# One interleaved list for the drain, the expert tiles and the last pass of a routed network

## The chip, the cores and the metric

One core of one Trainium2 chip. The time is the device time of one execution in microseconds (us); of several runs the median is given. A profile is one further execution, taken with the hardware profiler.

## The reference

16 images of 384 x 384 x 3 are cut into 24 x 24 patches and go through a tokenizer (patch projection, layer norm, feed-forward, attention in windows of 64, feed-forward). With a class row put before each image's 576 tokens, one layer follows:

```python
h = h + _L0_attn_ref(_layernorm(h, axis=-1), ...)   # two minGRU scans along the sequence
h = h + _L0_ffn_ref(_layernorm(h, axis=-1), ...)
# in _L0_ffn_ref: E = 6 experts, TOP_K = 2, D = H = 256
expert_logits = jax.nn.softmax(rh @ router_w2 + router_b2, axis=-1)
top_w, top_i = jax.lax.top_k(expert_logits, TOP_K)
routing_weights = jax.nn.softmax(top_w, axis=-1)
h1 = jax.nn.relu(jnp.einsum('bsd,edh->bseh', features, expert_w1) + expert_b1)
h2 = jax.nn.relu(jnp.einsum('bseh,ehf->bsef', h1, expert_w2) + expert_b2)
expert_out = jnp.einsum('bsef,efo->bseo', h2, expert_w3) + expert_b3
sel = jnp.take_along_axis(expert_out, top_i[:, :, :, None], axis=2)
combined = jnp.sum(sel * routing_weights[..., None], axis=2)
```

All is float32. The kernel multiplies with float16 pairs (high and low part, three matmuls for a product) and runs only the two chosen experts of a row.

## The kernel before

9216 tokens are 24 tiles of N = 384, numbered 1 to 24; tile 0 is the 16 class rows. Each engine runs its own program; semaphores order them. The program is a sequence of blocks. At the end of a block all engines wait for each other.

**Block 1** splits tokenizer and layer weights into float16 pairs. **Block 2** is the loop. `ORDER` is a list of stages written out by hand, `entries()` repeats it for all tiles, and each engine walks that same list and does its part of each entry in that order. A stage that fills a PSUM bank takes the next of eight banks in turn (`rounds`), and PE waits until the bank's last user has been read. The layer's stages of a tile are `mean1`, `var1`, `rstd1` (norm), `gru0`, `split0`, `gru1`, `mixed` (residual sum into `hin`, stored to `residual_dram` by SP), `mean2`, `var2`, `rstd2`, `router1`, `router2`, `rows` (transposed back, one row per token), `rank` (each row's slot at its experts) and `scatter0`, `scatter1`: POOL writes each row with its weight and number to `sorted_rows` by indirect DMA (L564). The last 35 entries have no tokenizer work left: the **drain**, tiles 22 to 24 (and with them the router of the last ones).

**Block 3, experts.** `sorted_rows` now holds each expert's rows one after the other. DVE computes from the counts in `base` the tables of JOBS = 78 jobs (L1307 to L1337): a job is 256 rows of one expert, with its first row (`row_i`), expert (`expert_i`) and biases (`job_b`). A job beyond the last one reads null rows. Six parts of expert weights are loaded through `staged` (three buffers), copied to `weh` by ACT (L1268) and split into `wel` by DVE (L1340). POOL pads the end of each expert's rows (L1191). Then the jobs run, software-pipelined in the order of `expert_entries()`:

```python
for it in range(-EXPERT_AHEAD, JOBS + EXPERT_LAG3):
    for stage, j in (("first", it), ("turn", it + EXPERT_AHEAD), ("second", it - EXPERT_LAG2), ("third", it - EXPERT_LAG3)):
```

SP loads a job's rows into `xs` (L1158, ring of four) and, each third job, 384 KB of `residual_dram` into `eres`, which holds all 9216 tokens at the end (L1162). `turn` transposes the rows (PE L1221, ACT copy to `xt`; DVE takes `goes_to` and `eshare` from the rows, L1358), `first` and `second` are product, ReLU and split (ACT `eh_h` L1280, DVE `efull` L1366 and `eh_l` L1370), `third` is product with bias, scaled by ACT into `ey` (two buffers, L1288), and POOL writes the two halves of `ey` to `chosen_rows` at the rows' numbers (L1198). ACT waits before `ey` until the writes of job j-2 have landed.

**Block 4, last pass.** The 9216 tokens are 32 halves (288 tokens, half an image). Per half SP loads both expert rows of each token into `yt` (576 KB, two buffers, L1394), POOL adds the two into `ys` (L1437), PE transposes them (L1427), DVE adds the residual from `eres` (L1454), and SP stores 288 KB of `out` (L1406, L1408). The class rows go the same way once (`yc`, L1417, L1442).

Of the kernel before, what the change touches and what calls it, by code (L numbers as in the profile page):

```python
# [54 lines left out]
QUARTER = 96  # L55
assert PATCHES % (6 * QUARTER) == 0 and N * 3 == PATCHES * 2

# [80 lines left out]
def groups():  # L138

    for stage, k, lo, hi in entries():  # L140
        if stage in GROUPS:
            for n in range(lo, hi):
                yield stage, k, n
        elif stage in ("gru0", "gru1"):
            yield stage + "_gate", k, lo
            yield stage + "_hid", k, lo
        elif stage == "rows":
            for j, _, _ in pieces(k):
                yield stage, k, j
        elif stage not in ("split0", "mixed", "scatter0", "scatter1"):  # L150
            yield stage, k, 0
# [61 lines left out]
EXPERT_LAG2, EXPERT_LAG3, EXPERT_AHEAD = 1, 2, 1  # L213
XS_RING, SMALL_RING = 4, 5


def expert_entries():

    for it in range(-EXPERT_AHEAD, JOBS + EXPERT_LAG3):
        for stage, j in (("first", it), ("turn", it + EXPERT_AHEAD), ("second", it - EXPERT_LAG2), ("third", it - EXPERT_LAG3)):  # L220
            if 0 <= j < JOBS:
                yield stage, j


def build_program(nc, patches, pos, wa, wb, cols, b3, ident, out):
# [4 lines left out]
    with ExitStack() as whole:  # L230
# [14 lines left out]
        S = {n: sem(n) for n in (*SIGNALS, "halfway")}  # L245

# [26 lines left out]
        plan, filled = rounds(groups(), 8)  # L273
        plan_full, _ = rounds([g for g in groups() if g[0] in FULL_USERS], RING)
        plan_square, _ = rounds([(s, k, 0) for s, k, _, _ in entries() if s in ("mean1", "mean2")], 1)


        with ExitStack() as ctx:
            wah, wal = sb(ctx, "wah", [P, WA_COLS], F16), sb(ctx, "wal", [P, WA_COLS], F16)
            wbh, wbl = sb(ctx, "wbh", [P, WB["expert1"]], F16), sb(ctx, "wbl", [P, WB["expert1"]], F16)  # L280
            table = sb(ctx, "table", [P, POSITIONS, M * N])
            raw = sb(ctx, "raw", [P, KP * N])
            pat_h, pat_l = sb(ctx, "pat_h", [P, KP * N], F16), sb(ctx, "pat_l", [P, KP * N], F16)
            z = sb(ctx, "z", [P, M, N])
            res = sb(ctx, "res", [P, CH, M, N])
            vexp_h = sb(ctx, "vexp_h", [P, CH, WINDOWS * 4, 2 * HD], F16)
            vexp_l = sb(ctx, "vexp_l", [P, CH, WINDOWS * 4, 2 * HD], F16)
            qk_bias = sb(ctx, "qk_bias", [P, 2 * M])
# [9 lines left out]
            half_c = sb(ctx, "half_c", [P, 1])  # L298
            raw_loaded, cls_in = sem("raw_loaded"), sem("cls_in")


            with ExitStack() as first:
                wraw = sb(first, "wraw", [P, 2, M * HF])
                qk_two = sb(first, "qk_two", [P, 2, 2 * M])
                wmean = sb(first, "wmean", [P, KP])
                parts = [(wah, wal, wa, a, a, size) for a, size in WA_PARTS]
                parts += [(wbh, wbl, wb, a, a, min(M * HF, WB["expert1"] - a)) for a in range(0, WB["expert1"], M * HF)]
                consts_loaded, consts_made, table_loaded = sem("consts_loaded"), sem("consts_made"), sem("table_loaded")

                def by_head(x, f):  # L310

                    return x.rearrange("p (a g f x) -> p a g f x", g=QUADS, f=2, x=HD)[:, :, :, f, :]

                def by_parity(x, f):

                    return x.rearrange("p (a f g x) -> p a f g x", g=QUADS, f=2, x=HD)[:, :, f, :, :]

                part_loaded = [sem("part_loaded%d" % n) for n in range(2)]
                part_hi, part_lo, centered, bias_mean, bias_centered = (
                    sem(n) for n in ("part_hi", "part_lo", "centered", "bias_mean", "bias_centered"))  # L320
                block = first.enter_context(nc.Block())

                @block.sync
                def _(sp):
                    for n, (_, _, src, a, _, size) in enumerate(parts):
                        if n >= 2:
                            sp.wait_ge(part_lo, n - 1)
                        sp.dma_start(wraw[:, n % 2, 0:size], src[:, a:a + size]).then_inc(part_loaded[n % 2], 16)
                        if n == 0:
                            for src, dst in ((cols, col[:, :]), (ident, idf[:, :])):  # L330
                                sp.dma_start(dst, src).then_inc(consts_loaded, 16)
                        elif n == 1:
                            sp.dma_start(raw[:, :], patches[0]).then_inc(raw_loaded, 16)
                            for j in range(POSITIONS):
                                sp.dma_start(table[:, j, :], pos[j]).then_inc(table_loaded, 16)
                            for g in range(QUADS):
                                for f in range(2):
                                    r = (2 * g + f) % 4 * HD
                                    sp.dma_start(qk_two[g * HD:(g + 1) * HD, f, :], cols[r:r + HD, BC["qkv"]:BC["qkv"] + 2 * M]
                                                 ).then_inc(table_loaded, 16)  # L340

                @block.tensor
                def _(pe):

                    pe.wait_ge(consts_made, 1)
                    pe.wait_ge(consts_loaded, 32)
                    pe.matmul(bank[0][:, 0:M], ones[:, :], col[:, BC["conv"]:BC["conv"] + M], start=True, stop=True
                              ).then_inc(bias_mean, 1)

                @block.scalar  # L350
                def _(act):
                    for n, (hi, _, _, _, a, size) in enumerate(parts):
                        if n == 0:
                            act.wait_ge(centered, 2)
                        else:
                            act.wait_ge(part_loaded[n % 2], 16 * (n // 2 + 1))
                        if n == QKV_PART:
                            for f in range(2):
                                w = act.activation(by_parity(hi[:, a:a + size], f), by_head(wraw[:, n % 2, 0:size], f), ACT.Copy, scale=WS)
                            w.then_inc(part_hi, 1)  # L360
                            continue
                        act.activation(hi[:, a:a + size], wraw[:, n % 2, 0:size], ACT.Copy, scale=WS).then_inc(part_hi, 1)

                @block.vector
                def _(dve):
# [7 lines left out]
                    for m in range(M):  # L373
                        if m == 0:
                            dve.wait_ge(bias_mean, 1)
                        else:
                            dve.wait_ge(bias_centered, m)
# [1134 lines left out]
```

## Time and profile before

| | |
|---|---|
| median of 3 runs | 2584.09 us (2579.69 to 2586.33) |
| the profiled execution, whole | 2582.43 us |
| its span, first to last instruction | 2580.7 us |
| granted clock, mean | 0.912 |
| PE busy | 2147.6 us (83%) |
| DVE busy | 1743.8 us (68%) |
| ACT busy | 1386.1 us (54%) |
| POOL busy | 968.0 us (38%) |
| moved by DMA | 152.43 MB |

Engines: PE multiplies matrices (its weight loads are PEld), DVE and ACT work on rows of 128 partitions, POOL is the general engine and issues indirect DMAs, SP issues the other DMAs. The clock is PE's, as a share of full speed. An engine's busy share is an average over stages that have different limits, so the stages are looked at one by one.

### The profile page before, as it was taken

Reading aid. Unit: us, or ns where it says so; the run is one execution under the profiler, and the core shown is the slowest. Engines: PE = TensorE matmul, PEld = TensorE weight load, DVE = VectorE, ACT = ScalarE, POOL = GpSimd, SP = SyncE. Lnnn points to the kernel's source line nnn. Section 1 sums busy time; section 2 is a strip of 40 time slices with the busy share of each in tenths; the row PEclk is TensorE's granted clock in tenths of the full one; section 3 lists DMA queues with packets and bytes.
Section 4 is the critical chain, followed back from the end, with each engine's and each line's share of the span. In section 5 each row is a group of like instructions: output and inputs, shape, how many; then the busy total and the mean of one; then the engine's idle time right before and its main releaser. Section 6 shows DMA issues by size and latency. Waiting matters only on the chain. (4 is left out here: it accounts for less than half of the span.)

```text
span 2580.7 us, 54617 instructions
## 1 busy us (share of the span) xinstructions
PE 2147.6 (83%) x20464; PEld 1464.7 (57%) x20464; DVE 1743.8 (68%) x3841; ACT 1386.1 (54%) x2556; POOL 968.0 (38%) x930
## 2 busy tenths in 40 slices
PE   2989797997979989798897989979874199999933
PEld 1656565665656656565565656656543177777722
DVE  3658769587685867858688695876854566666523
ACT  2556555555555555555565555555543266666600
POOL 4133333433334343433433334333233433433444
PEclk9999898998989989899898999989896599999955
DMA  4000101001010010100101010010001444444288
GB/s 154 2 23 23 38 25 39 32 20 38 25 45 26 20 38 25 47 24 20 38 30 46 25 38 32 20 38 7 26 7 37 157 127 132 136 135 129 93 215 230
DMA packets 75014, 152.43 MB, mean 59 GB/s; under 512 B 9292, under 2 KB 50552, under 8 KB 71304
## 3 DMA queue, kind: packets, MB, share of 16 engines
q1 hardware_dynamic: 59720, 107.83, 13.6%
q0 software_dynamic: 15040, 41.11, 4.6%
q8 instruction: 173, 2.83, 0.5%
q14 instruction: 81, 0.66, 0.1%
HBM read 88.39 MB, written 60.51 MB: 58 GB/s over the span
## 5 line engine op out<-in xcount | busy, mean ns | idle before, releaser
L256 PE MATMUL bank<-x_h,wah 128*128 128x384 f16 x1056 | 355.1, 336 | 1.0 <-DVE x_l L860 1.0
L257 PE MATMUL bank<-x_l,wah 128*128 128x384 f16 x1056 | 354.6, 336 | 0.0
L258 PE MATMUL bank<-x_h,wal 128*128 128x384 f16 x1056 | 353.7, 335 | 0.0
L511 POOL TENSOR_TENSOR hid_l<-full,hid_h 128x384 f16<-128x384 f32 x192 | 180.6, 941 | 357.4 <-ACT hid_h L758 357.4
L256 PE MATMUL bank<-hid_h,wah 128*128 128x384 f16 x768 | 258.7, 337 | 19.4 <-issue 18.7
L257 PE MATMUL bank<-hid_l,wah 128*128 128x384 f16 x768 | 259.2, 338 | 0.0
L258 PE MATMUL bank<-hid_h,wal 128*128 128x384 f16 x768 | 258.5, 337 | 0.0
L1198 POOL DMA_INDIRECT chosen_rows<-ey,goes_to x156 | 155.4, 996 | 255.0 <-DVE eshare L1359 193.5
L756 ACT ACTIVATE full<-bank,col 128x384 f32<-128x384 f32 x384 | 218.5, 585 | 54.9 <-PE bank L258 53.1
L858 DVE CAST hid_h<-full 128x384 f16<-128x384 f32 x192 | 123.7, 644 | 168.1 <-ACT full L756 166.2
L502 POOL TENSOR_TENSOR pat_l<-raw,pat_h 128x2304 f16<-128x2304 f32 x24 | 109.2, 4551 | 224.3 <-ACT pat_h L751 223.2
L564 POOL DMA_INDIRECT sorted_rows<-rows,slot x146 | 146.3, 1002 | 51.0 <-issue 26.5
L1280 ACT ACTIVATE eh_h<-bank,job_b 128x256 f16<-128x256 f32 x312 | 130.7, 470 | 42.3 <-PE bank L258 37.9
L764 ACT ACTIVATE full<-bank,col 128x384 f32<-128x384 f32 x144 | 82.0, 580 | 131.1 <-PE bank L258 130.8
L256 PEld LDWEIGHTS bank<-x_h,wah 128*128 128x128 f16 x1056 | 110.9, 105 | 69.0 <-issue 8.6
L258 PEld LDWEIGHTS bank<-x_h,wal 128*128 128x128 f16 x1056 | 106.1, 100 | 74.1 <-issue 9.1
L534 POOL TENSOR_TENSOR lsq<-lsq 128x384 f32<-128x384 f32 (+1 forms) x50 | 48.2, 964 | 262.1 <-ACT lsq L802 262.1
L1366 DVE TENSOR_SCALAR efull<-bank,job_b 128x256 f32<-128x256 f32 x312 | 136.0, 477 | 12.9 <-ACT eh_h L1280 12.3
L257 PEld LDWEIGHTS bank<-x_l,wah 128*128 128x128 f16 x1056 | 105.7, 100 | 65.0 <-issue 7.8
L977 DVE SCALAR_TENSOR_TENSOR cand<-soft,cand 128x384 f32<-128x384 f32 (+1 forms) x100 | 53.3, 533 | 129.7 <-ACT cand L824 129.4
L673 PE MATMUL bank<-half,ones 128*128 128x384 f32 (+1 forms) x100 | 52.9, 616 | 101.4 <-POOL half L532 101.4
L802 ACT ACTIVATE lsq<-lz 128x768 f32<-128x768 f32 (+1 forms) x50 | 40.9, 818 | 170.8 <-DVE lz L955 140.8
(281 smaller groups left out, 6576.5 us busy)
## 6 DMA issues: line engine op xcount, KB each, us to landing
raw<-patches SPq DMA_DIRECT2D x24, 1152.0 KB, 5.2
xs<-sorted_rows SPq DMA_DIRECT2D x78, 258.0 KB, 2.8
yt<-chosen_rows SPq DMA_DIRECT2D x32, 576.0 KB, 5.3
residual_dram<-hin SPq DMA_DIRECT2D x24, 384.0 KB, 2.8
eres<-residual_dram SPq DMA_DIRECT2D x24, 384.0 KB
out<-ob SPq DMA_DIRECT2D x16, 289.0 KB, 4.8
staged<-layer_weights SPq DMA_DIRECT2D x6, 768.0 KB, 6.2
out<-ob SPq DMA_DIRECT2D x16, 288.0 KB, 4.9
```

The lines of the kernel that those rows point to most:

```text
L256: pe.matmul(o, wh, xh, start=(k == 0), stop=False)
L257: pe.matmul(o, wh, xl, start=False, stop=False)
L258: mm = pe.matmul(o, wl, xh, start=False, stop=(k == len(terms) - 1))
L502: pool.tensor_tensor(pat_l[:, :], raw[:, :], pat_h[:, :], ALU.subtract).then_inc(S["raw_lo"], 1)
L511: pool.tensor_tensor(hid_l[:, k % CH, m, :], full[:, plan_full[stage, k, m][0], :], hid_h[:, k % CH, m, :], ALU.subtract).then_inc(S[stage ...
L564: pool.indirect_dma_start(sorted_rows, bass.IndirectOffsetOnAxis(ap=slot[0:q, k % 2, c, j:j + 1], axis=0), rows[0:q, j, :], None).then_inc ...
L756: a = act.activation(f, o[:, 0:N], ACT.Gelu_apprx_tanh, bias=bias(col, "ff1", m), scale=INV)
L764: act.activation(f, o[:, 0:N], ACT.Identity, bias=bias(col, "proj" if stage == "proj" else "ff2", m), scale=INV).then_inc(S[stage + "_out" ...
L858: dve.tensor_copy(high, src).then_inc(S[hi_name], 1)
L1198: pool.indirect_dma_start(chosen, bass.IndirectOffsetOnAxis(ap=goes_to[:, j % SMALL_RING, h:h + 1], axis=0), y[:, j % 2, h, :], None).then ...
L1280: a = act.activation(h_h[g][:, j % 2, m, :], o[:, m * SLOTS:(m + 1) * SLOTS], ACT.Relu, bias=job_b[:, g, m, j:j + 1], scale=INV)
L1366: d = dve.tensor_scalar(full[g][:, j % 2, m, :], o[:, m * SLOTS:(m + 1) * SLOTS], job_b64[:, g, m, j:j + 1], 0.0, ALU.add, ALU.max)
```

## The change

Block 2 ends behind its last tokenizer entry (`MAIN`). One block then runs one list, `tail_entries()`, made of the drain (re-ordered by hand, `DRAIN`), the jobs, and the last pass. All engines walk it.

- The rows of the first A_TILES = 15 tiles (10 images) and of the class tile are counted apart: `base_a` is a copy of `base` behind tile 15. The first JOBS_FULL = 40 jobs take only full groups of 256 rows among these. A second set of tables, behind the drain, deals out the other 38 jobs: first what is left of those 15 tiles (up to job 50), then the rest. Jobs 0 to 39 so need neither the pads nor the last 9 tiles.
- The first set of tables stands at the head, then six weight parts with two drain entries behind each (`staged` has two buffers), then the jobs, with one drain entry behind each second job stage (23 entries, jobs 0 to 11), then the second tables and, one in each of the next six jobs, the pads of one expert.
- The last pass of the first 20 halves (`pair` is the load and POOL's sum, `fold` transposes, residual sum and store) is spread over jobs 52 to 77; the sum of half h stands ahead of the transposes of half h-1. The last 12 halves follow behind the last job.
- `yt` has three buffers. The residual is no longer gathered whole in `eres`: 288 KB of it are loaded with each half into `rl`, a ring of four laid over `staged`.
- The ring of `goes_to` and `eshare` has six places for five. `turn` of an expert job is called `flip`. Small constants of the tables are made in block 1 (13 more POOL instructions).

```diff
+JOBS_FULL = -(-(A_ROWS - EXPERTS * (SLOTS - 1)) // SLOTS)
+JOBS_A = (A_ROWS - EXPERTS) // SLOTS + EXPERTS
+HALVES_A = A_TILES * N // (3 * QUARTER)
...
+XS_RING, SMALL_RING, FOLD_RING, LEFT_RING = 4, 6, 3, 4
+WEIGHT_GAPS = (2, 2, 2, 2, 2, 2)
...
+def fold_entries():
+
+    yield [("open", 0, 0, 1), ("pair", 0, 0, 1)]
+    for h in range(1, HALVES + 1):
+        entry = [("pair", h, 0, 1)] if h < HALVES else []
+        if h == 1:
+            entry.append(("cls", 0, 0, 1))
+        entry.append(("fold", h - 1, 0, M))
+        yield entry if h != HALVES_A else entry[::-1][:1] + [("close", 0, 0, 1)] + entry[:1]
+
+
+def tail_entries():
+
+    drain = list(DRAIN)
+    yield "tables", 0, 0, 1
+    for n in range(3 * M):
+        yield "weights", n, 0, 1
+        yield from drain[:WEIGHT_GAPS[n]]
+        drain = drain[WEIGHT_GAPS[n]:]
+    late = [("tables", 1, 0, 1)] + [("pads", e, 0, 1) for e in range(EXPERTS)]
+    folds = list(fold_entries())
+    folded = 0
+    for it, expert in expert_entries():
+        for n, e in enumerate(expert):
+            yield e
+            if drain and n % 2 == 1:
+                yield drain.pop(0)
+            elif not drain and late and n == 3:
+                yield late.pop(0)
+        if it >= JOBS_A + EXPERT_LAG3:
+            goal = 1 + HALVES_A * (it - JOBS_A - EXPERT_LAG3 + 1) // (JOBS - JOBS_A)
+            while folded < min(goal, HALVES_A):
+                yield from folds[folded]
+                folded += 1
+    for e in folds[folded:]:
+        yield from e
```

SP's new entries, in which `load_fold` is the load of a half and `store` that of its result; `chosen_landed` waits for the writes of so many jobs:

```diff
+                    def load_fold(h):
+                        if h >= HALVES:
+                            return
+                        if h >= FOLD_RING:
+                            sp.wait_ge(E["paired"], h - FOLD_RING + 1)
+                        if h >= LEFT_RING:
+                            sp.wait_ge(E["added"], h - LEFT_RING + 1)
...
+                        elif stage == "flip":
+                            load_rows(k + XS_RING - 1)
+                        elif stage == "open":
+                            chosen_landed(sp, JOBS_A)
...
+                        elif stage == "pair":
+                            if k < HALVES_A - FOLD_RING + 1 or k >= HALVES_A:
+                                load_fold(k + FOLD_RING - 1)
+                        elif stage == "close":
+                            chosen_landed(sp, JOBS)
+                            for h in range(HALVES_A, HALVES_A + FOLD_RING - 1):
+                                load_fold(h)
+                        elif stage == "fold":
+                            if k >= 1:
+                                store(k - 1)
```

## Rows read from the trace of the kernel before

**Rows 1.** The page, the span in 40 slices: PE's busy tenths.
```profile
PE   2989797997979989798897989979874199999933
```

**Rows 2.** Stages: length; busy PE, PEld, DVE, ACT, POOL (xcount); clock, DMA share, GB/s.
```profile
1916.70:1946.00 29.30, 13.82 (x62) 8.06 (x61) 12.97 (x21) 11.27 (x20) 5.61 (x6) 0.73 0.04 13
...
1946.00:2012.00 66.00, 28.70 (x144) 18.60 (x144) 23.79 (x85) 18.55 (x34) 27.64 (x34) 0.60 0.12 43
...
2012.00:2053.50 41.50, 1.01 (x8) 0.77 (x8) 26.68 (x38) 9.92 (x7) 22.18 (x29) 0.50 0.55 188
...
2053.50:2449.40 395.90, 392.99 (x3580) 311.06 (x3580) 249.25 (x622) 265.57 (x543) 152.82 (x154) 1.00 0.41 126
...
2458.80:2580.70 121.90, 40.98 (x200) 31.51 (x200) 35.78 (x81) 0.00 (x0) 57.53 (x32) 0.50 0.88 233
...
2345.00:2390.00 45.00, 45.00 (x415) 35.77 (x414) 28.62 (x72) 30.73 (x64) 17.66 (x19) 1.00 0.45 134
...
2400.00:2420.00 20.00, 19.85 (x184) 15.70 (x183) 12.59 (x33) 13.44 (x28) 8.03 (x9) 1.00 0.36 108
...
2480.00:2560.00 80.00, 27.29 (x135) 20.55 (x133) 25.55 (x57) 0.00 (x0) 39.55 (x22) 0.50 0.93 245
```

**Rows 3.** Chain that ended last, a piece of the last pass: start, us, what.
```profile
2475.03 5.03 DMA yt<-chosen_rows
...
2480.13 1.81 POOL ys L1437
```

**Rows 4.** Timeline at the end of the loop, POOL.
```profile
1917.60 0.99 POOL L520 TENSOR_TENSOR hin<-full,res 128x384 f32<-128x384 f32 x1 [2.82 <-ACT full L764]
```

**Rows 5.** Timeline at the block change behind the drain.
```profile
2009.33 0.96 POOL L564 DMA_INDIRECT sorted_rows<-rows,slot  x1 [0.30 <-issue]
...
2015.76 0.33 SPq L1137 DMA_DIRECT2D staged<-layer_weights  x1
```

**Rows 6.** Timeline of DVE and POOL before the first job: start, us, engine, line.
```profile
2023.20 0.16 DVE L1309 TENSOR_TENSOR count_e<-base,first_row 128x6 f32<-128x6 f32 x1
...
2025.19 0.56 DVE L1318 TENSOR_TENSOR past<-job_at,until 128x390 f32<-128x390 f32 x1
...
2034.45 5.09 DVE L1340 SCALAR_TENSOR_TENSOR wel<-staged,weh 128x1536 f16<-128x1536 f32 x3
...
2034.56 2.48 POOL L1191 DMA_INDIRECT sorted_rows<-blank,pad  x1 [0.30 <-issue]
...
2039.46 1.92 DVE L1346 TENSOR_SCALAR b3f<-b3f 1x1536 f32<-1x1536 f32 x2
...
2045.15 5.22 DVE L1340 SCALAR_TENSOR_TENSOR wel<-staged,weh 128x1536 f16<-128x1536 f32 x3
```

**Rows 7.** DMA issues of the whole span: KB each, median us to landing.
```profile
yt<-chosen_rows SPq DMA_DIRECT2D x32, 576.0 KB, 5.3
...
staged<-layer_weights SPq DMA_DIRECT2D x6, 768.0 KB, 6.2
...
sorted_rows<-rows,slot POOLq DMA_INDIRECT x146, 2.7
```

**Rows 8.** Timeline of PE from the end of the loop: a wait, then slower matmuls.
```profile
1916.68 0.33 PE L256 MATMUL bank<-ln_h,wbh 128*128 128x384 f16 x1
...
1920.42 0.33 PE L258 MATMUL bank<-ln_h,wbl 128*128 128x384 f16 x1
...
1926.78 0.50 PE L256 MATMUL bank<-ls_h,wbh 128*128 128x384 f16 x1 [6.03 <-DVE ls_l L1005]
```

**Rows 9.** Groups of POOL in the drain's second part, 1946 to 2012.
```profile
L564 POOL DMA_INDIRECT sorted_rows<-rows,slot x18 | 18.5, 1026 | 6.6 <-issue 3.7 <-POOL rows L559 1.9 <-DVE slot L1076 1.0
```

**Rows 10.** Timeline of the last pass: one half on PE and DVE.
```profile
2465.49 1.22 PE L1427 MATMUL bank<-idf,ys 96*128 96x96 f32 x6 [3.40 <-POOL ys L1437]
...
2466.27 0.94 DVE L1454 TENSOR_TENSOR ob<-bank,eres 128x288 f32<-128x288 f32 x2 [3.75 <-PE bank L1427]
```

**Rows 11.** Timeline of POOL in the first 75 us.
```profile
38.50 4.54 POOL L502 TENSOR_TENSOR pat_l<-raw,pat_h 128x2304 f16<-128x2304 f32 x1 [14.02 <-ACT pat_h L751]
```

More of the change, by code:

```diff
@@ new lines, with expert_entries @@
+WEIGHT_GAPS = (2, 2, 2, 2, 2, 2)
+EXPERT_STAGES = ("flip", "first", "second", "third")
+TAIL_STAGES = EXPERT_STAGES + ("tables", "weights", "pads", "open", "cls", "pair", "fold", "close")
+def expert_entries():
+    for it in range(-EXPERT_AHEAD, JOBS + EXPERT_LAG3):
+        yield it, [(stage, j, 0, 1) for stage, j in
+                   (("first", it), ("flip", it + EXPERT_AHEAD), ("second", it - EXPERT_LAG2), ("third", it - EXPERT_LAG3)) if 0 <= j < JOBS]
+def fold_entries():
[6 more added lines that the diff above has]
+        yield entry if h != HALVES_A else entry[::-1][:1] + [("close", 0, 0, 1)] + entry[:1]
@@ L142, in groups @@
+def groups(items):
+    for stage, k, lo, hi in items:
+        if stage in GROUPS or stage == "fold":
             for n in range(lo, hi):
@@ L149, in groups @@
                 yield stage, k, j
-        elif stage not in ("split0", "mixed", "scatter0", "scatter1"):
+        elif stage not in ("split0", "mixed", "scatter0", "scatter1", "tables", "weights", "pads", "open", "pair", "close"):
             yield stage, k, 0
@@ L323, in _, with load_weights @@
                 @block.sync
                 def _(sp):
-                    for n, (_, _, src, a, _, size) in enumerate(parts):
+                    work = on_sync(sp)
+                    def load_weights(n):
                         if n >= 2:
[L327 to L362, printed above, removed]
@@ L1273, in _ @@
+                    for stage, j, lo, hi in tail_entries():
+                        if stage == "weights":
+                            act.wait_ge(weight_loaded[j % 2], 16 * (j // 2 + 1))
+                            act.activation(weh[:, weight_part(j)], staged[:, j % 2, :], ACT.Copy, scale=WS).then_inc(E["weight_hi"], 1)
+                        elif stage == "flip":
+                            o = product_of(act, stage, j)
                             if j >= 2:
@@ L1278, in _ @@
                             g = 0 if stage == "first" else 1
+                            if g == 0 and j in (0, JOBS_FULL):
+                                act.wait_ge(E["tables"], 6 if j else 3)
+                            o = product_of(act, stage, j)
                             for m in range(M):
```

2111 lines of the change are left out of this document (1108 added, 1003 removed), and 5 rows, old and new, of the table DRAIN.

## The prediction

> **What bounds the kernel now.** I read the slices of the span first [rows 1]. Slices 1 to 29 are the tokenizer and layer loop, PE at 7 to 9 tenths; the change leaves them as they are. Behind them the reader is to see PE thinly used and then empty (slices 30 to 32), full (the jobs), and at 3 tenths (last pass). Only these are at stake. The table of stages [rows 2] cuts them up: the drain of the last tiles, PE busy 13.8 of 29.3 us and 28.7 of 66.0; then up to 2053.5 a stretch with PE busy 1.0 of 41.5 (block change, tables, expert weights); 395.9 us of jobs, PE busy 393.0 at clock 1.00; then, from 2458.8 on, 121.9 us of last pass with DMA at 0.88. Each stage waits for another resource: a chain of latencies, ACT and DVE behind weight loads, PE, DMA. The chain of waits [rows 3] shows the last pass as a loop: a `yt` load of 5 us, the POOL sum of 1.8, the next load.
>
> **What stays.** The last common work is the second `hin` sum of tile 23 on POOL, ending at 1918.6 [rows 4]. Before, the drain runs on in the same block; after, a block ends here. The price of a block change: the drain's last row write starts at 2009.3 and lands 2.7 later [rows 5, 7], the next block's first load goes at 2015.8. That is 3.7; I take 3.4, as here no write has to land. The new tail block starts at **1922**.
>
> **Head, until the jobs flow.** PE has gates of tile 23 to do, but flip 0 stands behind `var2` of tile 23, and the first product behind two weight parts. DVE has, before job 0: tables for 40 jobs, six splits of weights (5.1 + 5.2 = 10.3), the five bias instructions (from 2039.5 to 2045.2, 5.7) [rows 6], and the drain's own. Tables for all 78 jobs took from 2023.2 to 2034.5, 11.3 [rows 6]; for 40 between 5.8 (in proportion) and 11.3; I take 7.0, as the large instructions shrink and a dozen small ones don't. Drain on DVE: 13.0 busy in its first 29.3 us [rows 2], and about 4 more for `rstd1` and the first gate of tile 24. Sum 7.0 + 10.3 + 5.7 + 13.0 + 4.0 = 40. It can't be gapless: with two staging buffers in place of three, each load (6.2 to land [rows 7]) goes out only after the split two parts earlier. I add 6 for waits: jobs flow from 1922 + **46** = 1968, against 2053.5. Bounds: 40 with no wait; 60 if loads set the pace (three rounds of load 6.2, copy and split of 1.75 each, 29; half of the drain's 29.3; bias 5.7; first load and tables 10).
>
> **Mixed stretch: jobs 0 to 11 with 23 drain items.** A job is 395.9 / 79 = 5.01 us (78 jobs and one for filling and emptying) [rows 2], 12 are 60. The drain's PE work here: 36 gate matmuls at 0.163 (23 pitches between the first two of [rows 8]), 5.9, and about 8 for routers, means, variances, row transposes and ranks: 14 at full clock. That is less than the 28.7 of [rows 2] because most of it ran there at a low clock and some moves into the head. Sum 74 if nothing waits. DVE needs 12 x 3.2 (28.6 of 45.0 us [rows 2]) + 21 = 59, ACT 12 x 3.4 + 18 = 59: both under PE. POOL is the tight one: per job two writes at 0.96 with 0.3 between, 2.5, so 30; 18 row writes of the drain at 1.03 + 0.3, 24 [rows 9]; its other work 27.6 - 18.5 = 9.1 [rows 2, 9]; landings between `scatter0` and `scatter1` 5: 68. It is near PE, works in order, and each `mean`, `var` and `rstd` needs POOL between two PE items that stand two job stages (2.5 us) apart. PE was idle for 66.0 - 28.7 = 37.3 in the drain's second part; the job stages cover a part of each wait, queues behind job work add to it: I keep half, 19. 74 + 20 = **94**, so 12 jobs are done at 2062. Bounds 74, and 60 + 66.0 = 126 (the rest of the drain fully serial).
>
> The clock belongs here. In the drain PE stood idle for 6.0 us, and the next matmuls took 0.50 in place of 0.33 [rows 8]; granted were 0.73 and 0.60 in the drain's two parts, 1.00 among the jobs [rows 2]. Waits of 1 to 3 us between jobs should not bring that on; I charge nothing.
>
> A rule of the Trainium skill speaks against drain and jobs side by side. First the row: the write that starts at 2034.56 took 2.48, against 1.03 on average in the drain, while DVE ran three splits with two SBUF inputs from 2034.45 on [rows 6, 9]. The Trainium skill (SBUF — State Buffer, "SBUF: two separate sides") has the port pair that DVE and GpSimd share as an exclusive lock, held for a whole instruction; by that rule, the trace agrees. By the drain's row the 42 writes here cost what I charged; at 1.5 more each they would cost 63.
>
> **Second set of tables.** 38 jobs against 17 cut points: instructions of 646 elements. From 0.16 for 6 elements and 0.56 for 390 [rows 6] one gives 0.83; five of these, some 25 smaller ones and the biases make 14 on DVE, and each job stage needs DVE within 2 us. So **12** of it stall PE. Bounds 5 (DVE's free 1.8 us per job over five jobs) and 16. Pads: six times 2.5 + 0.3 + a landing on POOL, which has 2.5 free in a job and a two-deep `y` behind it: nothing, at most 5.
>
> **The other 66 jobs**: 395.9 - 60 = **336**.
>
> **Last pass, first 20 halves, among jobs 52 to 77.** PE: six transposes, 1.22 at the low clock [rows 10], some 0.7 at the full one; 19 x 0.7 = **13**. DVE 0.94 and POOL 1.8 [rows 3, 10] fit into a job's free time. DMA, in us of all 16 engines: a job without residual loads 0.36 x 5.01 = 1.8; a half 121.9 x 0.88 / 32 = 3.35 (`yt` and out); its residual (0.45 - 0.36) x 15.0 = 1.35 per 384 KB, 1.0 for 288 [rows 2]. 24 jobs and 20 halves need 43 + 87 = 130 of DMA and 24 x 5.01 + 13 = 133 of PE. Two resources at the brink: I add **8**, and **2** for the opening (SP holds until job 50 has landed; row loads are three jobs ahead). Bounds 0 and 30.
>
> The trace shows job writes beside row and residual loads at a DMA share of 0.45 [rows 2], never at 0.9. The Trainium skill (DMA: Bandwidth & Descriptors, "Queues, rings and completion order") has each DMA engine take turns between queues, packet by packet; then writes would not stand behind three queued `yt` loads, which would keep rival 3 small.
>
> **Last 12 halves.** From the last matmul (2449.4) to the first `yt` load (2458.8) 9.4 pass; without the block change 6. Then DMA: 12 x (3.35 + 1.0) = 52. Before it ran at 0.93 in the middle [rows 2], while two buffers made a loop of (5.3 + 1.8 + 0.3) / 2 = 3.7 us per half [rows 3, 7]; with three I take 0.92 again: 57. Behind the last landing sum, transposes, adds and store: 5. Together **68**, bounds 62 and 76.
>
> **Sum.** 1922 + 46 + 94 + 12 + 336 + 13 + 8 + 2 + 68 = 2501 for the span, against 2580.7. With 1.7 around it (2582.4 - 2580.7) the profiled execution would be 2503, 79 less; from the median, 2584.1, that is 2505, and with the rounding 2504. The first block gains 13 small POOL instructions of 0.1 to 0.3 each; POOL stood idle for 14.0 before its first `pat_l` [rows 11], which covers them.
>
> **Rivals.**
> 1. As summed: 2475 to 2530. Chance 0.56.
> 2. The mixed stretch goes at the pace of the chain or of POOL (the lock of the port pair, by the row of 2.48, would do it): 126 in place of 94, and with waits as long as the 6.0 after which the clock was low, up to 10 more for the jobs' matmuls: 2536 to 2546. For it: POOL's 68 of 94, in order. Against: one item per 2.5 us. Chance 0.20.
> 3. The halves among the jobs are bound by DMA: `chosen` writes land late, ACT waits for them (`y` is two deep), and all jobs behind ACT. The loop over two jobs: ACT 0.8, writes 2.6, landing L. At L = 2.7 it is 3.1 per job, hidden; at 9 it is 6.2, +1.2 x 24 = 29: 2533. Chance 0.13.
> 4. Slower than before: the same loop with 24 jobs losing 80, 3.4 each: (3.4 + L) / 2 = 8.4, so from L = 13 on, five times the 2.7. Loads at 0.93 of DMA landed after 5.3 [rows 7]. At 15 it is 2605. Chance 0.02.
> 5. Nearly all hidden: mixed 78, tables 7, DMA 2, end 63: 2472. Chance 0.08.
> 6. The tail doesn't do what it says, since the jobs can't start before the drain is through (weights late in the head, then in order): head 95, the drain's own length: 2504 + 49 - 34 = 2519, as little of the drain is then left to mix. Chance 0.01.
>
> **How the numbers follow.** Likeliest 2504. Range 2470 to 2545, from rival 5 up through 3 and 2; what is left out is the worst of 2, and 4. What a measurement of this kernel can tell from no change is about 0.3%, 8 us. All but 4 lie below 2576: faster 0.97, same 0.01, slower 0.02.
>
> **What would show it.** Right: first job product at 1962 to 1970; PE full at clock 1.00 from 2075 on; one gap of about 12 on PE near job 12, released by DVE; DMA at 0.9 over the last 25 jobs and to the end; last halves 4.7 us apart. Wrong: clock under 0.9 in the mixed stretch; ACT `ey` waiting for `chosen_rows`; PE waiting for POOL among the halves.

## The result and the profile after

The changed kernel takes **2483.36 us** (median of 4 runs, 2481.78 to 2485.72) against 2583.59 for the kernel before beside it: a ratio of **0.9614** (0.9597 to 0.9631), 100 us less. The forecast was 2504 with a range of 2470 to 2545. The profiled execution took 2485.72 with a span of 2484.0, where the forecast's sum had a span of 2501.

The page of the changed kernel, the span in 40 slices (62.1 us each), answers to [rows 1]:

```profile
PE   2989799897998979989799897997987688999992
...
PEclk9999899898998989989899898998998799999995
DMA  4000000101001010010100101001000334335878
```

PE's hole in slices 31 and 32 is filled from 4 and 1 tenths to 7 and 6. In slices 38 and 39 DMA is at 8 and 7 tenths while PE is at 9: the two resources that took turns before now work side by side. The stages of the changed kernel answer to [rows 2] (length; busy PE, PEld, DVE, ACT, POOL; clock, DMA share, GB/s):

```profile
1922.00:1963.00 41.00, 23.43 (x91) 12.66 (x92) 33.04 (x48) 23.08 (x31) 7.64 (x8) 0.65 0.50 161
1963.00:2060.50 97.50, 81.95 (x723) 63.20 (x724) 69.62 (x206) 58.19 (x119) 46.68 (x49) 0.96 0.30 91
2060.50:2073.00 12.50, 4.31 (x36) 3.39 (x34) 11.99 (x29) 2.70 (x5) 8.05 (x10) 0.74 0.23 76
2073.00:2283.00 210.00, 206.04 (x1869) 162.72 (x1868) 135.97 (x329) 138.71 (x284) 93.60 (x99) 0.99 0.41 120
2283.00:2418.00 135.00, 132.97 (x1203) 105.20 (x1201) 115.83 (x232) 80.02 (x165) 82.55 (x69) 0.98 0.85 244
2418.00:2484.00 66.00, 15.37 (x78) 11.65 (x78) 13.94 (x32) 0.52 (x2) 24.94 (x15) 0.53 0.85 227
```

In order: the head, where DVE is the fullest engine (33.04 of 41.00); drain and jobs side by side, PE 84% busy; the second set of tables, where DVE works for 11.99 of 12.50 us and PE for 4.31; jobs alone; jobs with the first 20 halves of the last pass, PE at 98% with DMA at 0.85; and the last 12 halves. What stops PE stands in its timeline, here the first job product and the longest waits up to the close (start, us; in brackets the idle time ahead and what ended it):

```profile
1962.97 0.28 PE L328 MATMUL bank<-xt,weh 128*128 128x256 f16 x1 [1.46 <-issue]
...
1979.12 0.28 PE L1417 MATMUL bank<-b3hl,b3ones 64*128 x1 [3.10 <-DVE eh_l L1617]
...
2034.30 0.50 PE L328 MATMUL bank<-lr_h,wbh 128*128 128x384 f16 x1 [3.97 <-POOL lr_l L638]
...
2071.01 0.39 PE L328 MATMUL bank<-eh_h,weh 128*128 128x256 f16 x1 [8.19 <-DVE eh_l L1617]
...
2282.47 0.74 PE L1455 MATMUL bank<-idf,ys 96*128 96x96 f32 x3 [3.96 <-POOL ys L1384]
...
2431.27 1.22 PE L1455 MATMUL bank<-idf,ys 96*128 96x96 f32 x6 [11.06 <-POOL ys L1384]
```

The waits are the tables (8.19), the opening of the last pass (3.96), and a few of POOL's and DVE's latencies among the jobs. Between 2282.5 and 2414 there is none above 1 us.

To set terms against each other I use the DVE instruction that makes `goes_to`, one for each job. Job 12's stands at 2113.27 before and at 2050.06 after, 63.2 us earlier. From the last matmul (2449.4 before, 2417.4 after) the lead is 32.0. So 31.2 are given back among the jobs: 10.8 at the tables (25.87 from job 13 to 16, against three pitches of 5.01), 7.4 at the opening (12.43 from job 55 to 56, less one pitch), and the remaining 13.0 are the transposes (PE was busy for 13.0 us with those of L1455 from 2283 to 2418). Behind the last matmul 66.4 us pass.

### The profile page after: what moved, and what is told of

It reads as the page before. It is cut to its first block and busy times, and to the rows that moved or that the text cites. A ratio compares the mean times of both kernels' runs of the same rounds, so it can differ in the third digit from the quotient of the medians.

```text
span 2484.0 us, 54694 instructions
## 1 busy us (share of the span) xinstructions
PE 2133.2 (86%) x20464; PEld 1451.7 (58%) x20464; DVE 1778.7 (72%) x3873; ACT 1383.1 (56%) x2556; POOL 968.4 (39%) x937
## 5 line engine op out<-in xcount | busy, mean ns | idle before, releaser
L1613 DVE TENSOR_SCALAR clipped<-bank,job_b 128x256 f32<-128x256 f32 x312 | 136.2, 478 | 105.1 <-ACT eh_h L1480 103.7
L1617 DVE SCALAR_TENSOR_TENSOR eh_l<-clipped,eh_h 128x512 f16<-128x512 f32 x156 | 134.1, 860 | 5.4
```

The source lines that it names most:

```text
L1613: d = dve.tensor_scalar(clipped[g][:, j % 2, m, :], o[:, m * SLOTS:(m + 1) * SLOTS], job_b64[:, g, m, j:j + 1], 0.0, ALU.add, ALU.max)
L1617: dve.scalar_tensor_tensor(h_l[g][:, j % 2, :, :], clipped[g][:, j % 2, :, :], INV, h_h[g][:, j % 2, :, :], ALU.mult, ALU.subtract).then_i ...
```

## Experiments

Each ratio is to the kernel before, run beside it on the same chip. Their intervals are about 0.0013 to 0.0017 to either side, so two kernels that differ by less than some 0.002 (5 us) are not told apart. "Above" and "below" are differences of ratios times 2583.6.

### Drain ahead of the jobs

```diff
-WEIGHT_GAPS = (2, 2, 2, 2, 2, 2)
+WEIGHT_GAPS = (2, 2, 2, 2, 2, 25)
...
-            elif not drain and late and n == 3:
+            elif not drain and late and n == 3 and it >= 12:
```

> All 35 drain entries stand ahead of job 0, the second tables stay where they were. Theory (mixing hides the drain's latencies): the 23 moved entries cost 27 us more than bare jobs where they are mixed in (first product 1963.0 to job 12, 87.1 against 59.8 before) and about 66 alone, the second part of the old drain, so +39 us, 2522. Rival (POOL and the in-order engines lose among the jobs what the mixing saves): within 10 us of the changed kernel, 2475 to 2493.

Measured: 2513.47, ratio 0.9736 (0.9721 to 0.9751), 31.5 above the changed kernel. Its stages, the head up to the jobs and the first jobs:

```profile
1922.00:2020.00 98.00, 47.77 (x218) 28.28 (x219) 58.10 (x131) 38.87 (x60) 28.60 (x32) 0.62 0.24 80
2020.00:2078.00 58.00, 56.74 (x502) 44.59 (x500) 36.19 (x91) 37.91 (x76) 22.25 (x24) 0.94 0.36 109
```

Alone, the drain leaves PE half idle at a clock of 0.62. The first job product comes at 2018.94, 56.0 later; at job 12 the difference is 27.7. So the rest of the drain costs 56 us by itself and about 27 among the jobs (87 us from the first product to job 12's `goes_to`, against 60 for twelve jobs). Mixing is worth some 30 us: the theory holds, though it had 39.

### All halves behind the last job

```diff
-        if it >= JOBS_A + EXPERT_LAG3:
+        if it >= JOBS + EXPERT_LAG3:
```

> All 32 halves behind the last job. Theory (the end is bound by DMA, the halves among the jobs cost little but PE's own transposes): 20 halves at 4.2 us are 84 behind the jobs, less 13 of transposes and 7 of the opening among them: +64 us, 2547. Rival (the end is a loop of load, sum, transposes, add and store): 20 halves at 5 us or more, +80 and more, 2563. Rival 2 (the halves among the jobs slow them through DMA): the jobs gain more than 20 us, +50 or less.

Measured: 2546.81, ratio 0.9869 (0.9853 to 0.9884), 66 above: as expected. The jobs with no halves among them, and the last pass:

```profile
2070.00:2380.00 310.00, 310.00 (x2823) 245.11 (x2822) 202.40 (x495) 210.28 (x429) 132.38 (x139) 0.99 0.40 118
2400.00:2540.00 140.00, 38.90 (x192) 29.70 (x192) 29.79 (x77) 0.00 (x0) 57.36 (x32) 0.50 0.96 248
```

PE full with DMA at 0.40, then PE at 28% with DMA at 0.96: the halves among the jobs fill the idle resource of each stage with the other's work. With the run before, this splits the gain of 100 us: some 32 for the mixed drain and 66 for the twenty halves. A version with neither wasn't run. The 2 us that this sum leaves for it are a balance and not nothing. With the drain ahead, job 12 still comes 35.5 us earlier than in the kernel before (2077.73 against 2113.27), because tables and weights now go beside the drain. Of this the second tables take 10.8, and the last pass is longer now that each half brings its residual: with all halves behind the jobs, 147.9 us from the last job matmul to the end against 131.3, a half 4.4 against 3.6.

### Sum in the same unit as its transposes

```diff
-    yield [("open", 0, 0, 1), ("pair", 0, 0, 1)]
+    yield [("open", 0, 0, 1)]
...
-        entry.append(("fold", h - 1, 0, M))
+        entry.append(("fold", h, 0, M))
```

> The sum of a half stands directly ahead of its own transposes, not one unit earlier. Theory (PE in order waits out POOL's queue): behind each third product PE waits 0.9 (ACT) + 2.5 (two row writes) + 1.8 (sum) + 0.2 = 5.4 us, 19 times, +100 us, 2585, and the clock may fall on top. Rival (it waits only for the sum): 19 x 2 = +38, 2521. Rival 2 (the lead is worth nothing as DMA has slack and sets the end): within 8.

Measured: 2618.38, ratio 1.0139 (1.0124 to 1.0155). With this one line of order undone the change makes the kernel slower than before, 136 us above the changed one. Its timeline around one half, PE:

```profile
2450.94 1.22 PE L1455 MATMUL bank<-idf,ys 96*128 96x96 f32 x6 [5.38 <-POOL ys L1384]
```

POOL ahead of it:

```profile
2446.83 0.96 POOL L1378 DMA_INDIRECT chosen_rows<-ey,goes_to  x1 [2.75 <-ACT ey L1489]
2448.09 0.96 POOL L1378 DMA_INDIRECT chosen_rows<-ey,goes_to  x1 [0.31 <-issue]
2449.08 1.81 POOL L1384 TENSOR_TENSOR ys<-yt 96x768 f32<-96x768 f32 x1
```

And the table of 100 us of such jobs:

```profile
2400.00:2500.00 100.00, 62.26 (x447) 47.40 (x445) 34.60 (x89) 29.64 (x62) 30.07 (x25) 0.76 0.47 134
```

The chain is all there: the sum stands on POOL behind the two writes of the job just done, which wait for ACT's `ey`, which waits for the job's last product. PE's next work in order is the transposes of that sum, so PE stands still for `ey`, two writes and the sum. From 2283 to the last job matmul there are nineteen such waits, 103.8 us together, near what was expected. The rest is the clock: granted 0.76 instead of 1.00 in this stretch. From job 55's `goes_to` to the last job matmul PE is busy for 175.7 us in place of 135.7, with the transposes of a half at 1.22 instead of 0.7.

### Opening with its loads one job ahead

```diff
-    yield [("open", 0, 0, 1), ("pair", 0, 0, 1)]
+    yield [("open", 0, 0, 1)]
+    yield [("pair", 0, 0, 1)]
...
-            goal = 1 + HALVES_A * (it - JOBS_A - EXPERT_LAG3 + 1) // (JOBS - JOBS_A)
+            goal = 1 + (HALVES_A + 1) * (it - JOBS_A - EXPERT_LAG3 + 1) // (JOBS - JOBS_A)
```

> The first loads of the last pass stay in their place, sums and transposes of all halves among the jobs come one job later. Theory (the opening stalls PE for 4.0 us on the first half's load and lowers its clock behind it): -7 us, 2476. Rival (the DMA-bound end gives it back, as the last loads among the jobs come later too): within 2 us of the changed kernel.

Measured: 2480.14, ratio 0.9605 (0.9592 to 0.9618), not told apart from 0.9614. The stretch of the opening, in this kernel and then in the changed one:

```profile
2262.00:2300.00 38.00, 38.00 (x353) 30.56 (x352) 29.70 (x64) 24.44 (x51) 19.43 (x17) 1.00 0.82 220
```

```profile
2262.00:2300.00 38.00, 34.04 (x291) 27.06 (x289) 23.73 (x51) 20.22 (x42) 16.97 (x15) 0.91 0.74 200
```

The wait is gone and job 77 comes 6.2 us earlier, at 2397.64, so the opening did cost what the trace of the changed kernel says. The end of the span comes 4.3 earlier, between what the theory (7) and the rival (at most 2) had; the whole times can't decide.

### Second tables in pieces

```diff
-    late = [("tables", 1, 0, 1)] + [("pads", e, 0, 1) for e in range(EXPERTS)]
+    late = [("tables", c, 0, 1) for c in range(1, 13)] + [("pads", e, 0, 1) for e in range(EXPERTS)]
...
-            elif not drain and late and n == 3:
+            elif not drain and late and (n == 3 or n == 1 and late[0][0] == "tables"):
```

> The second part of the tables is made in twelve pieces of about 1 us, one behind each of two stages of the jobs from job 12 on, instead of in one block of 10.8 us. Theory (the block stops TensorE for 8.19 us, and the low clock behind it costs the rest): DVE has about 1.8 us free in each job of 5.0, so the pieces fit over six jobs; no idle of 8 us behind job 12, and 2473 us, 9 to 11 less than the changed kernel. Rival (DVE has nothing free there: the stall is only spread over the jobs): at most 3 us less, 2480 to 2484, with jobs 12 to 18 longer than 5.0 us.

Measured: 2481.08, ratio 0.9616 (0.9602 to 0.9631), no different from the changed kernel. In its time the theory missed; in the trace it holds. The stretch in which PE was busy for 4.31 of 12.5 us, and the longest wait left there:

```profile
2060.00:2073.00 13.00, 11.57 (x109) 8.97 (x107) 10.15 (x29) 7.49 (x18) 9.40 (x10) 1.00 0.40 132
```

```profile
2070.70 0.28 PE L328 MATMUL bank<-xt,weh 128*128 128x256 f16 x1 [1.39 <-ACT xt L1472]
```

From the first product to job 55, 304.9 us pass instead of 313.4: 8.5 are gained, so DVE had room for most of the pieces. Its last DMA packet ends at 2472.5, 10.6 us ahead of the changed kernel's 2483.15, but the span ends at 2477.7. What is recorded there is the instruction with which POOL closes its program (a DRAIN, of no work of the kernel's own), and the common end of all engines stands behind it. Its duration in ns, here and then in the changed kernel:

```profile
L1211 POOLq DRAIN  x1: 10807/10807/10807, 2466.7 to 2466.7; - x1
```

```profile
L1211 POOLq DRAIN  x1: 2475/2475/2475, 2476.9 to 2476.9; - x1
```

It takes 10.8 and 8.7 us in the two later versions with tables in pieces, and 1.9 to 2.5 in all others. The time from the last packet to the end is 5.2 us here, 5.5 and 3.4 in those two, and 0.8 in all others. So the engine that ends late is POOL; why its closing instruction lasts longer isn't shown. It takes back 4.3 of the 10.6 us. The remaining 6.3 stand between the two profiled executions, of which this version's (2479.42) lies below its median and the changed kernel's (2485.72) above its own.

### Bias of the third layer on POOL

```diff
+                        if stage == "weights" and k == 3:
+                            pool.wait_ge(E["b3_loaded"], 32)
...
+                                pool.tensor_scalar(b3f[r:r + 1, :], b3f[r:r + 1, :], 0.5, WS, ALU.add, ALU.mult).then_inc(E["b3_made"], 1)
...
-                                    dve.tensor_scalar(b3f[r:r + 1, :], b3f[r:r + 1, :], 0.5, WS, ALU.add, ALU.mult).then_inc(E["b3_made"], 1)
```

> The five instructions on the third-layer bias move from DVE, behind its fifth split of weights, to POOL, behind its third. Theory (the head is bound by DVE's tables and splits): the first job product comes about 5 us earlier than 1962.97, and the time is 2478. Rival (POOL works in order and the bias delays its part of the drain, or the head is bound by the gates): the first job product at 1963 or later, 2483 to 2490.

Measured: 2491.93, ratio 0.9656 (0.9642 to 0.9669), 11 above: the rival's number and a little worse, though not for its reason. POOL's timeline in the head:

```profile
1939.26 4.40 POOL L1367 TENSOR_SCALAR b3f<-b3f 1x1536 f32<-1x1536 f32 x2 [0.16 <-POOL lsq L626]
1943.72 3.39 POOL L1370 CAST b3hl<-b3f 1x1536 f16<-1x1536 f32 x2
1947.20 3.21 POOL L1372 TENSOR_TENSOR b3hl<-b3f,b3hl 1x1536 f16<-1x1536 f32 x1
1955.06 1.45 POOL L633 TENSOR_TENSOR linv<-ldev,minus_half 128x3 f32<-128x3 f32 x1 [4.65 <-DVE ldev L1043]
```

`linv` comes 5 us later than in the changed kernel (1950.07), PE waits 12.81 for it in place of 6.40, and the first job product comes at 1968.42. But POOL isn't what holds `linv`: it is done with the bias at 1950.41 and then waits 4.65 us itself, for DVE. Two lines of DVE beside the bias, and then the same two in the changed kernel:

```profile
1939.42 2.91 DVE L1598 SCALAR_TENSOR_TENSOR wel<-staged,weh 128x1536 f16<-128x1536 f32 x1 [2.34 <-ACT weh L1478]
1947.56 3.26 DVE L1080 TENSOR_TENSOR_SCAN state<-forget,state_cls,cand 128x192 f32<-128x192 f32 x1
```

```profile
1940.83 1.76 DVE L1587 SCALAR_TENSOR_TENSOR wel<-staged,weh 128x1536 f16<-128x1536 f32 x1 [2.34 <-ACT weh L1467]
1944.67 0.62 DVE L1080 TENSOR_TENSOR_SCAN state<-forget,state_cls,cand 128x192 f32<-128x192 f32 x1
```

The five DVE instructions with two SBUF inputs that meet POOL's bias take 11.4 us in place of 4.1. What took 5.7 us on DVE takes 11.0 on POOL and makes DVE 7.3 us longer, just where `linv` waits for it. So this run doesn't tell whether the head is bound by DVE's work: DVE got more of it and not less. Nor was there much to gain: 3.8 of the bias's 5.7 us stand behind the first job product in the changed kernel (the last instruction ends at 1966.7).

### Three output buffers

```diff
-                ob = sb(third, "ob", [P, 2, M, 3 * QUARTER + 1])
+                ob = sb(third, "ob", [P, OUT_RING, M, 3 * QUARTER + 1])
```

> The sums with the residual go into a ring of three output buffers instead of two. Theory (the last halves behind the last job are bound by the bytes moved: the DMA engines are 0.99 busy there and 4.2 us go by per half): 2483, within 3 us of the changed kernel, and the wait of DVE for a stored output gets smaller only because it moves to the loads. Rival (the ring of outputs is the bound: DVE waits 36.6 us for stores there): 2478 or less.

Measured: 2479.50, ratio 0.9610 (0.9597 to 0.9623), not told apart from the changed kernel. Its issues in the last 66 us (KB each, median us from issue to landing), and then the same of the changed kernel:

```profile
yt<-chosen_rows SPq DMA_DIRECT2D x12, 576.0 KB, 8.5
staged<-residual_dram SPq DMA_DIRECT2D x12, 288.0 KB, 9.2
out<-ob SPq DMA_DIRECT2D x7, 288.0 KB, 9.2
```

```profile
yt<-chosen_rows SPq DMA_DIRECT2D x12, 576.0 KB, 5.5
staged<-residual_dram SPq DMA_DIRECT2D x12, 288.0 KB, 6.7
out<-ob SPq DMA_DIRECT2D x7, 288.0 KB, 7.3
```

Every transfer lands later, and yet a half takes 3.9 us instead of 4.3 (first to last transposes behind the close: 2429.85 to 2472.81 against 2431.27 to 2478.54, eleven steps each). With DMA fully busy in the middle of both ends, 282 GB/s were moved here and 267 in the changed kernel (2430 to 2470). So the two output buffers did cost some 4 us behind the jobs, and the theory that bytes alone set the end is too simple; the whole time can't tell it from nothing.

### Eighteen tiles in the first part

```diff
-A_TILES = 15
+A_TILES = 18
```

> Eighteen tiles of the first part instead of fifteen: 24 halves of the last pass lie among 18 jobs and 8 behind the last, instead of 20 among 15 with 12 behind. Theory (DMA becomes the bound among the jobs, which takes 4.2 us a half where the DMA share is 0.99, and the rest of the queues' work comes on top): about 2490 to 2496. Rival (the jobs stay bound by TensorE at 6.6 us for a job and a half's transposes, and four halves fewer lie behind the last job at 4.2 us): 2466 to 2472.

Measured: 2508.97, ratio 0.9725 (0.9710 to 0.9741), 29 above. Both expectations missed; the loss is more than twice the 7 to 13 us of the DMA theory, with DMA at 0.81 only from 2283 to 2460. POOL around one boundary between jobs, PE behind it, and PE's waits from 2283 to 2460 (total, times, longest):

```profile
2402.23 0.96 POOL L1378 DMA_INDIRECT chosen_rows<-ey,goes_to  x1 [0.30 <-issue]
2403.22 1.82 POOL L1384 TENSOR_TENSOR ys<-yt 96x768 f32<-96x768 f32 x1
...
2414.37 3.57 POOL L1384 TENSOR_TENSOR ys<-yt 96x768 f32<-96x768 f32 x2
```

```profile
2416.23 1.22 PE L1455 MATMUL bank<-idf,ys 96*128 96x96 f32 x6 [4.92 <-POOL ys L1384]
```

```profile
PE bank L1455 <- POOL ys L1384: 33.0, 9, 4.9
```

With 24 halves for 18 jobs, every third boundary carries two halves. Then the sum "one unit ahead" of its transposes stands at the same boundary as they do, behind the writes of the same job, and PE waits 4.9 us at a low clock: the wait of the third experiment, once in three jobs. From job 55's `goes_to` to the last job matmul 181.5 us pass in place of 141.3; the four halves fewer behind it save 17.5 (48.8 against 66.4). One unit ahead hides the sum only where a job lies between the units. In the changed kernel, 20 halves among its jobs never meet at one boundary.

### Three improvements together, and a thinner drain

The first joins the last three single changes that did no harm: the opening one job ahead, the tables in pieces, the third output buffer.

> The opening with its sum one job ahead, the second tables in pieces, and three output buffers, all in one. Theory (the first two only let the last job end earlier, and the end behind it takes its time by its bytes and its loads in flight, which the third output buffer eases by 0.4 us a half): last job 15 us earlier than in the changed kernel, of which some 8 to 10 arrive, ratio 0.958 to 0.959. Rival (the pieces of tables collect nothing at the end, as in the run with them alone): ratio 0.960 to 0.961.

Measured: 2474.54, ratio 0.9590 (0.9577 to 0.9603), 6 below the changed kernel and just beyond what can be told apart. Job 77 comes 8.4 us earlier, though the first product came 2.5 later: 11 are gained on the way, not 15. At one place a suspect of the forecast seems to appear, in ACT's waits from 2060 to 2080:

```profile
ACT ey L1490 <- DMA chosen_rows<-ey,goes_to: 8.0, 1, 8.0
```

ACT can't write `ey` until the row writes of two jobs before have landed, which is the loop of rival 3, but not its cause. ACT had made that job's `ey` by 2059.4; POOL started its writes at 2069.50 only, behind six writes of the drain and a wait of 2.63 us for one of them to land, with DMA at 0.43 from 2060 to 2070. It happens once, and stops PE for 4.55 us.

The second has besides one drain entry for each job:

```diff
-            if drain and n % 2 == 1:
+            if drain and n == 3:
```

> The three together, and one entry of the drain behind each job instead of two, so that it lasts until job 25 or so. Theory (TensorE's waits among jobs 0 to 12, 13 us by rows of 1.3 to 4.0 us, are latencies of POOL's steps which more work between them hides): the last job 10 us earlier than with the three alone, ratio lower by 0.002 to 0.004. Rival (what is gained among the jobs is given back behind the last of them): ratio within 0.001 of the three alone.

Measured: 2471.71, ratio 0.9574 (0.9561 to 0.9587), the lowest time of all whole kernels here, 10 below the changed one; against the three alone 0.0016, too little to be told from nothing. Job 24 comes at 2108.99 instead of 2119.36, so 10.4 us are gained while the drain lasts, as the theory has it. Then, SP's waits from 2170 to 2195 and PE behind them:

```profile
SPq L1284 <- DMA sorted_rows<-blank,pad: 23.1, 1, 23.1
```

```profile
2192.48 1.01 PE L1404 MATMUL bank<-idh,xs 128*128 128x128 f16 x8 [5.81 <-issue]
```

The pads are late now, since they stand behind the drain in the list. SP may load the rows of job 40 only once all pads have landed, and holds 23.1 us; three jobs of rows are in the ring, the fourth isn't. By job 41 only 1.5 of the 10.4 are left. A version with the pads ahead of the tables wasn't tried.

### Residual loads left out

From the fifth half on, this kernel loads one partition of the residual in place of 128, and its sums add what an earlier half left there.

```diff
-                        sp.dma_start(rl[:, h % LEFT_RING, :, :], left[:, :, a:a + 3 * QUARTER]).then_inc(picked_loaded[h % FOLD_RING], 16)
+                        p = 1 if h >= LEFT_RING else P
+                        sp.dma_start(rl[0:p, h % LEFT_RING, :, :], left[0:p, :, a:a + 3 * QUARTER]).then_inc(picked_loaded[h % FOLD_RING], 16)
```

> The changed kernel with its residual loads cut to one partition from the fifth half on, so that the sums add old data: a quarter of the bytes of a half is gone. Theory (the halves behind the last job go by the bytes moved, 1.15 MB in 4.3 us): 3.2 to 3.4 us for a half, 11 to 13 us less, ratio 0.957. Rival (they go by the time that a load and a store take to land, with two outputs in flight): 4.0 us or more for a half, at most 4 us less, ratio 0.960 or more.

Measured: 2471.02, ratio 0.9581 (0.9568 to 0.9594), 8.5 below: nearer to the theory (11 to 13) than to the rival (at most 4). A half behind the close takes 3.4 us (2426.20 to 2463.67, eleven steps), four fifths of 4.3 for three quarters of the bytes. So bytes are most of what the end costs; the three output buffers show that the transfers in flight are a part of the rest.

### Residual in a ring of three

```diff
-XS_RING, SMALL_RING, FOLD_RING, LEFT_RING = 4, 6, 3, 4
+XS_RING, SMALL_RING, FOLD_RING, LEFT_RING = 4, 6, 3, 3
```

> The residual in a ring of three instead of four. Theory (loads are held back by the ring of three for the expert rows and by the two outputs, so the fourth place does nothing among the jobs and little behind them): within 2 us of the changed kernel, ratio 0.961 to 0.962. Rival (with three, a load waits for the sum with the residual of the half three before, which is behind that half's transposes, and each half behind the last job takes longer): 6 us or more above, ratio 0.964 or more.

Measured: 2524.59, ratio 0.9784 (0.9770 to 0.9797), 44 above. The theory fell. SP's waits from 2300 to 2500:

```profile
SPq L1297 <- DVE ob L1633: 117.4, 22, 6.9
```

The load of half k + 2 is issued at the sum of half k. With three places it has to wait until the residual of half k - 1 has been added, and that comes behind its own transposes, which stand after the sum of half k in the list. SP works in order, so each half is loaded only when the half three before it is done, to the end of its adds: 22 waits, one for each, 7.5 us for a half at the end (2457.98 to 2502.95, six steps) instead of 4.3. The fourth place, one line of the change, is worth 44 us: moving the sum a unit ahead makes the adds lie a unit further behind the loads, and the ring must be longer by that unit. With four places SP still waits there 15 times, 31.4 us in all from 2300 to 2500; a fifth place wasn't tried.

## Why the forecast was right in its direction and 20 us too long

**Start and head.** Forecast 1922 and 46 us. SP's first load of the tail block goes out at 1920.26, and the first job product comes at 1962.97, within the 1962 to 1970 given for it: 41 from 1922. Here two terms were off and partly cancelled. DVE's work was not 40 but 33.04: of the bias's 5.7 us only 1.9 stand before the first product, the tables had started at 1920.31, and the drain's part took some 14 where 17 were forecast. The waits were not 6 but 8. Whether DVE's work or the chain through POOL and PE sets the end of the head is not shown, since the bias move made DVE's part longer.

**Mixed stretch.** This step was mis-sized: 94 forecast, 87 measured. PE stood idle for 15.5 of 97.5 us, where I had kept 19 to 20 for waits, and what is left of the 27 us that the drain adds, some 12, is less than the 14 that I gave its work. With the head, 140 were forecast and 128 measured, the largest part of the error. "I charge nothing" for the clock was near but not true: behind the wait of 3.97 us the clock fell for a while. The stretch 2030 to 2040 of the changed kernel:

```profile
2030.00:2040.00 10.00, 6.03 (x36) 4.01 (x34) 1.46 (x4) 2.42 (x6) 5.54 (x6) 0.66 0.19 68
```

The row writes of the drain took 1.08 us on average among the jobs (15 of them), against 1.03 in [rows 9]: the 2.48 of [rows 6] did not come back. DVE's long splits were done by then. Three of the writes took 1.56, 1.23 and 1.54 us; each started while DVE ran an `eh_l` (0.69 us) or `ls_l` (0.96), both with two SBUF inputs, and lasted longer by about what was left of it. The Trainium skill (SBUF — State Buffer, "SBUF: two separate sides") has the port pair as a lock held for one whole instruction. By that rule, the trace agrees.

**Second tables.** 12 forecast, 10.8 measured, and the large instructions took the 0.83 us that I had interpolated. Right in size and place.

**Halves among the jobs.** The total was near (23 forecast, 20.4 measured) but two of its terms were wrong and cancelled. Transposes 13: measured 13.0. DMA 8: measured 0, PE was busy for 99.95 of 100 us:

```profile
2300.00:2400.00 100.00, 99.95 (x933) 79.89 (x931) 90.20 (x183) 62.59 (x130) 60.95 (x51) 1.00 0.89 260
```

Opening 2: measured 7.4. I had counted SP's hold for job 50 and not that the first sum has POOL's writes and a load ahead of it while PE already stands before the transposes, at a low clock afterwards.

That DVE's 0.94 and POOL's 1.8 fit into a job's free time was right for PE, but it left out what the two do to each other. Each of POOL's 14 sums from 2300 to 2400 meets an `eh_l` of DVE, and all 14 of those take 1.95 to 2.61 us in place of 0.69:

```profile
2305.06 1.81 POOL L1384 TENSOR_TENSOR ys<-yt 96x768 f32<-96x768 f32 x1
2305.23 2.20 DVE L1617 SCALAR_TENSOR_TENSOR eh_l<-clipped,eh_h 128x512 f16<-128x512 f32 x1
```

In the version with all halves behind the jobs, where no sum of POOL meets an `eh_l`, all 156 of them take 0.69 to 0.76. DVE so is busy for 90 of these 100 us. PE had no wait through it, but DVE was as near to being the bound as DMA.

Rival 3 had little of its chance: in this stretch ACT has no wait for `chosen_rows`, with DMA at 0.89. The Trainium skill (DMA: Bandwidth & Descriptors, "Queues, rings and completion order") has the queues served in turns, packet by packet, so that writes don't stand behind queued loads; by that rule, the trace agrees. The one wait of 8.0 us in the version with three improvements came through POOL's order and not through loads.

**Last 12 halves.** 68 forecast, 66.4 measured. I gave 4.7 us a half and it was 4.3; the close took longer instead, 11.06 us of PE's wait. That both nearly cancel is luck.

**Sum.** 1922 + 128 + 10.8 + 336 + 20.4 + 66.4 = 2483.6, against a span of 2484.0. The forecast's 17 us too many are 12 from head and mixed stretch, 1.2 from the tables, 2.6 from the halves and 1.6 from the end. The 20 between 2504 and the median hold 3 more: the forecast went on from a median above its profiled execution, and here the profiled execution lies 2.4 above the median. The rivals 2 and 4 didn't come. But rival 4's other side is close by: a sum one place later in the list is slower than before, through PE's wait for POOL and not through late landings. The forecast had no price for that, nor for the residual's fourth place.

## What to carry to other kernels

When two stages with different bounds are laid into each other, read for every wait which unit of other work lies between producer and consumer in the order of their engines: here one job between a sum and its transposes decides over 136 us, and two units at one boundary undo it. Lengthening the distance between load and last use by a unit can need one more place in a ring on that path; the residual's was worth 44 us here. Before work goes to POOL, look at which DVE instructions with two SBUF inputs will run beside it: the bias cost DVE more time than it freed. A saving among the jobs arrives only in part where the end behind it has its own pace, so take the lead job by job and look where it shrinks.

## What the runs showed of the hardware

DMA engines that are busy all the time can still move more: 267 GB/s with two outputs in flight, 282 with three, though each transfer took some 2 to 3 us longer to land. DVE instructions with two SBUF inputs take longer beside POOL: an `eh_l` of 0.69 us took 2.20 beside a POOL sum of 1.81, and a scan of 0.62 us took 3.26 beside POOL's subtraction on one partition (3.21). Waits of PE were followed by matmuls at the low clock in some cases and not in others: 3.10 us of idle, then 0.28; 3.97, then 0.50 for a matmul of 384 columns, which takes 0.33 at the full clock [rows 8]; 8.19, then 0.39 for one of 256 columns, in place of 0.28. A wait of 5.4 us for each half brought the granted clock to 0.76 over 100 us. And versions with the tables in pieces end their span 3.4 to 5.5 us behind their last DMA packet, the others 0.8: POOL's closing instruction takes 8.7 to 10.8 us there, 1.9 to 2.5 in the others, and nothing in the records explains why.
